# Attention kernel: set-up in groups, second audio in free buffers, first maxima by sixteen direct transfers

**Trace summary.** One profiled execution on the slowest core, in us unless ns is written; L12 is line 12 of the kernel. 1 busy time (PEld: TensorE's weight loads), 2 busy tenths in 40 slices (PEclk: granted clock), 3 DMA queues, 4 the chain that ended last, 5 costly groups with the idle time before them and its releaser, 6 DMA issues.

```text
span 807.9 us, 19761 instructions
## 1 busy us (share of the span) xinstructions
PE 782.9 (97%) x7517; PEld 532.1 (66%) x7517; DVE 634.2 (78%) x1379; ACT 587.1 (73%) x1109; POOL 344.5 (43%) x344
## 2 busy tenths in 40 slices
PE   5978999999999999999999999999999999999997
PEld 4845667666676667666766667666676666665553
DVE  6678889778987879787887879778897887779851
ACT  4712867787777877788677877778677877777685
POOL 7474421964149530775129630584317741020000
PEclk9875999999999999999999999999999999999999
DMA  4864667075642768146660857336680653514300
GB/s 150 191 94 64 115 128 125 2 108 159 99 79 29 114 149 136 20 72 146 107 121 2 125 147 118 55 48 96 152 142 9 91 105 58 97 26 70 62 5 14
DMA packets 49885, 73.28 MB, mean 91 GB/s; under 512 B 13160, under 2 KB 43384, under 8 KB 49792
## 3 DMA queue, kind: packets, MB, share of 16 engines
q1 hardware_dynamic: 49104, 72.03, 49.9%
q10 hardware_dynamic: 688, 0.00, 0.0%
HBM read 25.78 MB, written 6.87 MB: 40 GB/s over the span
## 4 chain that ended last, share of the span: by engine, by line
PE 91%; DVE 3%; DMA 3%; ACT 1%; issue 1%; SPq 1%; ACTq 0%
PE mixed L733 25%; PE found L709 22%; PE sides L417 18%; PE scores L685 13%; PE sides L628 3%; PE found L714 2%; PE sides L664 2%; PE sides L647 2%; PE sides L652 1%; DMA audio<-in_ctx 1%; DVE piece_max L892 1%; DMA text<-in_x 1%; PE sides L659 1%; DVE audio L427 1%; PE sides L640 1%
## 5 line engine op out<-in xcount | busy, mean ns | idle before, releaser
L892 DVE TENSOR_REDUCE piece_max<-found 128x1 f32<-128x512 f32 x768 | 500.5, 683 | 105.2 <-PE found L709 102.6
L859 ACT ACTIVATE probs<-scores 128x512 f32<-128x512 f32 x811 | 441.2, 597 | 157.7 <-PE scores L685 151.3
L685 PE MATMUL scores<-q_rows,k_rows 51*128 51x256 f32 x1622 | 314.6, 310 | 0.8 <-ACT probs L859 0.6
L709 PE MATMUL found<-k_rows,q_rows 51*128 51x512 f32 x768 | 293.5, 459 | 5.4 <-DVE piece_max L892 2.7
L709 PEld LDWEIGHTS found<-k_rows,q_rows 51*128 51x128 f32 x768 | 144.6, 189 | 132.3 <-DVE piece_max L892 95.6
L733 PE MATMUL mixed<-probs,v_rows 128*17 128x256 f32 x3328 | 223.2, 382 | 0.4 <-ACT probs L859 0.4
L685 PEld LDWEIGHTS scores<-q_rows,k_rows 51*128 51x128 f32 x1622 | 207.4, 185 | 7.3 <-ACT probs L859 3.7
L733 PEld LDWEIGHTS mixed<-probs,v_rows 128*17 128x17 f32 x3328 | 74.6, 96 | 69.7 <-ACT probs L859 1.6
L427 POOL TENSOR_SCALAR audio<-audio,mean_var,rstd 128x256 f32<-128x256 f32 x91 | 110.2, 1221 | 21.7 <-DVE rstd L1008 19.2
L1118 POOL TENSOR_TENSOR rstd<-var_eps,minus_half 128x13 f32<-128x13 f32 x8 | 19.6, 2456 | 151.6 <-DVE var_eps L992 151.6
L1154 POOL CAST audio_hi<-audio_t 128x512 fp32r<-128x512 f32 (+1 forms) x49 | 27.7, 565 | 89.7 <-ACT audio_t L809 89.7
(11 more groups left out here) (112 smaller groups left out, 771.1 us busy)
## 6 DMA issues: line engine op xcount, KB each, us to landing
k_rows<-k_parts SPq DMA_DIRECT2D x360, 100.1 KB
audio<-in_ctx SPq DMA_DIRECT2D x24, 512.0 KB, 5.1
q_rows<-q_scratch SPq DMA_DIRECT2D x48, 128.0 KB, 4.6
q_scratch<-q_parts SPq DMA_DIRECT2D x8, 512.0 KB, 7.1
k_rows<-v_rows SPq DMA_DIRECT2D x24, 100.1 KB
text<-in_x SPq DMA_DIRECT2D x8, 256.0 KB, 2.8
residual<-in_x SPq DMA_DIRECT2D x8, 256.0 KB, 4.0
out_dram<-result SPq DMA_DIRECT2D x8, 256.0 KB, 2.6
```

The lines of the kernel that those rows point to most:

```text
L685: mm = nc.tensor.matmul(score_bank(b, at)[:, T * j:T * (j + 1)], k_rows[first:first + ALL_ROWS, 2 * q + j, P * c:P * (c + 1)], q_rows[firs ...
L709: mm = nc.tensor.matmul(bank[:, 0:FIND], q_rows[rows, b % 2, pair, P * c:P * (c + 1)], k_rows[rows, pair, FIND * piece:FIND * (piece + 1)] ...
L859: nc.scalar.activation(probs[:, k % PROBS, 2 * T * half:2 * T * (half + 1)], score_bank(b, at), ACT.Exp)\
L892: last = nc.vector.tensor_reduce(piece_max[:, q % 2, row, piece:piece + 1], bank[:, 0:FIND], AX.X, ALU.max)
```

**Old kernel.**

| what | value |
|---|---|
| median of 3 runs | 809.11 us (808.71 to 810.8) |
| profiled execution, its own time | 810.05 us |
| its span | 807.9 us |
| TensorE (PE) busy | 782.9 us, 97% |
| VectorE (DVE) busy | 634.2 us, 78% |
| ScalarE (ACT) busy | 587.1 us, 73% |
| GpSimd (POOL) busy | 344.5 us, 43% |
| mean granted TensorE clock | 0.975 |

**Computes.**

```python
a = layer_norm(audio_kv, gamma, beta)
Q = split_heads(hidden_states @ Wq.T)          # 8 x 16 x 256 x 16
K = split_heads(a @ Wk.T)                      # 8 x 16 x 1601 x 16
V = split_heads(a @ Wv.T)
scores = einsum('bhtd,bhsd->bhts', Q, K) * scale
scores = where(mask, scores, -inf)
out = einsum('bhts,bhsd->bhtd', softmax(scores), V)
return hidden_states + tanh(gate) * (merge_heads(out) @ Wo.T)
```

**Change tried.** The set-up is rebuilt. The first audio is normalised in three groups (4, 4 and 5 pieces). TensorE and ScalarE follow one written order of units, and VectorE follows its own. The mask is loaded first. The second batch's audio goes into buffers that are free in the set-up (halves of `probs`, and `residual`, `result`, `attn`) and is normalised from there into `audio`. K's rows are counted by pairs of heads, with the mask's rows first, and a quad's search starts on its first pair. The maxima of the very first quad go from `neg_turned` into Q's rows by sixteen direct transfers instead of by the scratch. One link of the refinement of the inverse root is merged into another. The core of the diff:

```diff
+FIRST_ORDER = "QT0 QP0 QP1 XT0 XT1 XT2 XT3 XT4 XT5 XT6 K0 V0 V1 K1 V2 V3 K2 K3 V4 V5 V6 V7 V8 K4 K5 K6 K7 V9 V10 V11 V12".split()
+FIRST_AT = {f"{u[1]}{u[2]}": at for at, u in enumerate(UNITS) if u[3] == 1}
+FIRST_UNITS = [FIRST_AT[name] for name in FIRST_ORDER]
...
-HIGH_BY_ACT = 4
+FIRST_GROUPS = ((0, 4), (4, 8), (8, SC))
+SECOND_DMAS = -(-SC // 2)
...
-QUAD_DMAS = QUAD * len(K_ROWS) + 2
+PAIR_DMAS = (2 + 2 * len(K_ROWS), 2 * len(K_ROWS))
...
+        def wait_pair(eng, pair, times):
+            eng.wait_ge(pair_in[pair], DMA * PAIR_DMAS[pair % 2] * times)
+        def wait_quad(eng, q, times):
+            for pair in (2 * q, 2 * q + 1):
+                wait_pair(eng, pair, times)
...
+        def second_audio(g):
+            if g < PROBS:
+                return probs[:, g, DC * D:DC * D + 2 * D].rearrange("p (c d) -> p c d", d=D)
+            return (residual, result, attn)[g - PROBS][:, :, :]
+        def raw_audio(n, c):
+            return second_audio(c // 2)[:, c % 2, :] if n == 1 else audio[:, c, :]
+        def audio_loaded(n, c):
+            return (second_in[c // 2], DMA) if n == 1 else (audio_in[c // 4], DMA * (n if n > 1 else 1))
...
+        def load_second(sp):
+            for g in range(SECOND_DMAS):
+                if g < SECOND_DMAS - 1:
+                    sp.dma_start(second_audio(g), ctx[1, 2 * P * g:2 * P * (g + 1), :].rearrange("(c p) d -> p c d", p=P))\
+                      .then_inc(second_in[g], DMA)
+                else:
+                    sp.dma_start(second_audio(g)[0:SLAST, 0, :], ctx[1, (SC - 1) * P:S, :]).then_inc(second_in[g], DMA)
...
+            sp.dma_start(mask_u8[:, :], mask).then_inc(mask_in, DMA)
             load_audio(sp, 0, [0])
             load_weight(2)
             load_text(sp, 0)
             load_audio(sp, 0, range(1, AUDIO_DMAS))
-            sp.dma_start(mask_u8[:, :], mask).then_inc(mask_in, DMA)
-            for n in (0, 1, 3):
+            for n in (0, 1):
                 load_weight(n)
+            load_weight(3)
+            load_second(sp)
...
+                for par in range(2):
+                    row = TILE * par + MASK_ROW
+                    sp.dma_start(k_rows[row:row + 1, 2 * q:2 * q + 2, :].bitcast(F32),
+                                 bias_scratch[n:n + 1, :].unsqueeze(1).broadcast_to([1, 2, SPAD]))\
+                      .then_inc(pair_in[2 * q], DMA)
                 for j in range(QUAD):
                     frm = P // 2 * (q % 2) + HD * j
                     for row, part in K_ROWS:
                         first = TILE * (j % 2) + row
                         sp.dma_start(k_rows[first:first + HD, 2 * q + j // 2, 0:S].bitcast(F32),
                                      parts_of_k(n, q // 2)[frm:frm + HD, part, 0:S].bitcast(F32))\
-                          .then_inc(quad_in[q], DMA)
-                for par in range(2):
-                    row = TILE * par + MASK_ROW
-                    sp.dma_start(k_rows[row:row + 1, 2 * q:2 * q + 2, :].bitcast(F32),
-                                 bias_scratch[n:n + 1, :].unsqueeze(1).broadcast_to([1, 2, SPAD]))\
-                      .then_inc(quad_in[q], DMA)
+                          .then_inc(pair_in[2 * q + j // 2], DMA)
+            def load_first_neg():
+                sp.wait_ge(max_turned, 1)
+                for i in range(P // BLOCK):
+                    for part in range(NEGS):
+                        for par in range(2):
+                            frm = BLOCK * i + QUAD * TC * part + 2 * TC * par
+                            row = TILE * par + NEG_ROW + part
+                            sp.dma_start(q_rows[row:row + 1, 0, 0:2, :].bitcast(F32)
+                                           .rearrange("p h (c i t) -> p (h c) i t", c=TC, t=BLOCK)[:, :, i, :],
+                                         neg_turned[frm:frm + 2 * TC, :]).then_inc(first_neg_in, DMA)
 
             def load_neg(n, q):
 
+                if n == 0 and q == 0:
+                    load_first_neg()
+                    return
                 sp.wait_ge(max_turned, QUADS * n + q + 1)
-                wait(sp, neg_in[q], 2 * DMA * n)
+                wait(sp, neg_in[q], 2 * DMA * (n - (q == 0)))
...
+                    if b >= 0:
+                        load_audio(sp, b + 2)
...
+                if b == 0:
+                    sp.wait_ge(normed, 2 * SC)
...
+                    if b == 0 and q == 0:
+                        pe.wait_ge(first_neg_in, DMA * FIRST_NEGS)
+                    else:
+                        pe.wait_ge(neg_in[q], 2 * DMA * (b + (q > 0)))
...
                 if body_b == -1 and n == 0:
-                    pe.wait_ge(taken["MT"], 1)
+                    pe.wait_ge(taken["W"], 4)
                 if n == 0:
-                    pe.wait_ge(quad_in[q], DMA * QUAD_DMAS * (b + 1))
+                    wait_pair(pe, 2 * q, b + 1)
                     pe.wait_ge(q_in, DMA * Q_DMAS * (b + 1))
                     pe.wait_ge(q_cleared, 2 * (b + 1))
                 last = last_use(SEARCHES, at, FOUND_BANKS, body_b)
                 if last is not None:
                     _, lq, ln, d = SEARCHES[last[0]]
                     pe.wait_ge(found_taken, FINDS * (QUADS * (body_b + last[1] + d) + lq) + ln + 1)
+                if n == BIG_FINDS // 2:
+                    wait_pair(pe, 2 * q + 1, b + 1)
...
+            def setup():
+                transpose_mask()
+                transpose_weight(2)
+                for name in FIRST_ORDER:
+                    if name == "XT2":
+                        transpose_weight(0)
+                        transpose_weight(1)
+                    if name == "V4":
+                        pe.wait_ge(taken["MT"], 1)
+                        transpose_weight(3)
+                    kind, index, n, at = first_unit(name)
+                    free_side(-1, at)
+                    unit(kind, index, n, at)
+                pe.wait_ge(dve_ready, 1)
+            setup()
...
-                        for tile in (whole, audio_hi[:, i, to:to + width])[:2 if n == 0 and index < HIGH_BY_ACT else 1]:
+                        for tile in (whole, audio_hi[:, i, to:to + width])[:2 if n == 0 else 1]:
...
+                    if b == 0 and k == 0:
+                        act.wait_ge(normed, SC + 2 * PROBS)
...
+                take_mask()
+                take_weight(2, 1)
+                act.wait_ge(dve_ready, 1)
+                for name in FIRST_ORDER:
+                    if name == "XT2":
+                        take_weight(0, 2)
+                        take_weight(1, 3)
+                    if name == "V4":
+                        take_weight(3, 4)
+                    take(*first_unit(name))
...
+                    if quad == 1:
+                        dve.wait_ge(first_neg_in, DMA * FIRST_NEGS)
+                    elif quad > 1:
+                        lq, times = (quad - 1) % QUADS, (quad - 1) // QUADS + 1
+                        dve.wait_ge(neg_stored[lq], DMA * (times - (lq == 0)))
...
-                    if index >= HIGH_BY_ACT:
-                        whole, where = audio_places(index)
-                        nc.vector.tensor_copy(audio_hi[where], whole).then_inc(first_high, 1)
-                        dve.wait_ge(first_high, index - HIGH_BY_ACT + 1)
...
+                    nc.vector.scalar_tensor_tensor(t[1], var_eps[:, lo:hi], -0.5, t[0], ALU.mult, ALU.mult)\
+                        .then_inc(newton_chain, 1)
                 else:
-                    nc.vector.tensor_tensor(rstd[:, :], y, t[2], ALU.mult).then_inc(rstd_ready, 1)
-            def first_normalisation():
-                for c in range(SC):
-                    statistics(0, c)
-                    if c > 0:
-                        aggregate(0, c - 1)
-                aggregate(0, SC - 1)
-                add_eps(0)
-                split_weights()
-                for link in range(4):
-                    refine(0, link)
-                dve.wait_ge(rstd_ready, 1)
-                for c in range(SC):
-                    normalise(nc.vector, c)
+                    nc.vector.scalar_tensor_tensor(rstd[:, lo:hi], t[1], 1.5, y, ALU.add, ALU.mult)\
+                        .then_inc(rstd_ready, 1)
...
+            def setup():
...
+                first, second, third = groups_of(0)
+                gather(0, *first[1:])
+                add_eps(*first, first[2])
+                centre(*first)
+                gather(0, *second[1:])
+                add_eps(*second, second[2])
+                take(*first_unit("QP0"))
+                gather(0, *third[1:])
+                add_eps(*third, third[2])
+                take(*first_unit("QP1"))
+                centre(*second)
+                centre(*third)
+                take(*first_unit("XT0"))
+                take(*first_unit("XT1"))
+                split_weights()
+                take(*first_unit("XT2"))
+                take(*first_unit("XT3"))
+                take(*first_unit("K0"))
```

(213 more changed lines are left out.)

2 lines of the change are left out of this document (removed).

**After the run.** The kernel now needs 1.8% more time.

| what | before | after |
|---|---|---|
| median | 809.68 us (808.71 to 810.8, 4 runs) | 824.46 us (820.78 to 826.35, 4 runs) |
| ratio to before | | 1.0177, 95% interval 1.0136 to 1.0217 |
| profiled execution, its own time | 810.05 us | 826.35 us |
| its span | 807.9 us | 824.5 us |
| TensorE busy | 782.9 us | 787.7 us |

What follows compares the result with a forecast made beforehand. TensorE was taken as full in the steady state, the set-up before it as bound by the synchronous queue and transfers. 809.1 - 7.5 (earlier first search) + 0.8 (direct transfers) = 802.4 us; predicted 802.5 us, range 799 to 806.5.

Steps and rivals of the forecast that it cites:

- picture of what the old set-up waited for: Set-up before: second audio takes 11.88 us to land while K's rows are issued; TensorE waits 2.59 us, first search at 49.05 us.
- I expect the first four K splits to end near 32 us as before: Set-up: K splits keep their end near 32 us, so issue ends near 38 us and first search starts about 41.5 us.
- ScalarE's extra work and the order of units: Set-up K splits: ScalarE gets more of the first split and V units stand between K units; end still near 32 us.
- sixteen take about 4.5 us: Direct transfers of the first maxima: two small ones take 0.56 us of issue, so sixteen about 4.5 us; charged 0.5 to 1 us.
- 6.03 us, as forecast: Ten reductions after the first transposition: they take 6.03 us anyway, beside direct transfers that would let scores start after 6.3 us.
- The way to a slower kernel that the prediction named: Direct transfers at 0.78 us of issue each: TensorE waits some 8 us more, time about 812 us; chance of slower 0.07.
- only the time until it gets there can move: Whole kernel: TensorE is full in the steady state, so only the time before that can change.
- a gain for the first search: First search starts after the mask rows and six of twelve K transfers: about 5.9 us of issue instead of 10.6 us.
- The second audio no longer blocks: Set-up: second audio moves far ahead into free buffers, so VectorE's statistics and the fourth K split no longer wait for it.
- The searches' reductions keep their length: Searches: paced by VectorE, they keep their length.
- not 7.5 us: First search: forecast to start at about 41.5 us, 7.5 us earlier than before.

**Why the prediction was wrong.**

The prediction was 802.5 us, a gain; the kernel takes 824.46 us, where the kernel before took 809.68. The main cause is that GpSimd's fills of K's rows were moved beside VectorE's normalisation and held it up: with the fills moved out of its way alone, the kernel took 813.22 us. The prediction's picture of what the old set-up waited for was right, but it read only the engines that waited and not what the new order puts side by side.

- **The main step that failed: "I expect the first four K splits to end near 32 us as before".** After these splits, by which VectorE leaves K as a high and a low part, K's rows are issued. The splits ended at 45.0 us, where they had ended at 32.3 us. The change fills K's rows with ones on GpSimd right after the inverse roots, and so the four fills of 2.9 us fall on VectorE's normalisation. A piece of it that met a fill ended with it: four pieces took 2.45 to 3.46 us, where the free ones took 0.4. The nine pieces of the second and third group took 13.45 us. With the fills moved behind the normalisation alone, the nine took 3.08 us, the first search started at 43.5 us instead of 55.1, and the kernel gained 11 us. The prediction weighed ScalarE's extra work and the order of units, and had no term for GpSimd at all. It could have had one: in the kernel before, a cast of 0.17 us took 1.21 us and ended with a fill. The Trainium skill's page "SBUF — State Buffer" (section "Who interferes with whom") says that VectorE and GpSimd share one pair of SBUF ports by an exclusive lock, which VectorE's copies, casts and `tensor_scalar` can need in their fast modes, and that whoever comes second blocks fully. The trace agrees: pieces end with the fills, within 0.2 us. The same section says that a VectorE instruction with two SBUF inputs is not in conflict with a GpSimd instruction that only writes; the audio splits beside the fills kept 0.64 us.

- **"sixteen take about 4.5 us".** The prediction meant the issue of the sixteen direct transfers of the first maxima. They took 9.94 us, 0.57 to 0.66 each. The price was that of the two loads from DRAM, 0.28 each. A nearer row stood in the same timeline: the store of the same 128-partition tile, 0.59 us. So the transfers ended after VectorE's ten reductions (6.03 us, as forecast) and TensorE idled 4.93 us. With these maxima sent through the scratch in DRAM again, and nothing else changed, the kernel took 817.65 us. The way to a slower kernel that the prediction named, costly issues, was thus half right: 0.57 rather than 0.78 us each, and not the main cause.

- **"only the time until it gets there can move", that is, until TensorE is full: not so.** The mask's rows were moved ahead of K's in every batch. The prediction counted this as a gain for the first search; it did not ask what then stands just ahead of the next store. The store of the maxima then landed later, and at the first scores of the last quad six batches lost 0.3 to 1.8 us each: the lag against the kernel before grew by 4.8 us over the batches. With the mask's rows last again from the second batch on, it grew by 0.3 us, and the kernel took 820.45 us.

- **What held.** The second audio no longer blocks: its statistics run without a wait. The searches' reductions keep their length (14.44 us for the first 24). With all three causes taken away, the kernel took 803.53 us, ratio 0.9937 (0.9913 to 0.9962) to before: a gain of 5.4 us. That this lies near the forecast is in part luck. The first search then starts at 44.0 us, 5.0 us earlier than before and not 7.5 us; TensorE's projections, not K's rows, still end last ahead of it. And the first scores gain another 1 us that the prediction had not counted, since the cast of the maxima no longer meets a fill.

**What to carry to other kernels.**

When work on one engine is moved earlier, list what the other engines do in the new stretch, and above all whether a GpSimd fill comes to lie beside VectorE's casts and scalar operations, the two kinds that were held here: put long fills under VectorE work that the trace shows to be unaffected. Price an issue by the row whose access pattern is nearest, not whose size is, and multiply by the count on its queue. A reordering of transfers made for the start acts in every repetition; look at what now stands ahead of the next latency-bound transfer.

**What the runs showed of the hardware.**

The hold is not a slow-down by a factor but a wait to the end of the other instruction: a piece of 0.4 us took up to 3.46 us, a cast of 0.17 us took 1.21 us, and both ended within 0.2 us of a fill. Splits of 0.64 us beside the same fills kept their length. Issue time differs with the form of a transfer more than with its size: 0.27 us for a load of 4 KB from DRAM, 0.57 us for a direct one of 0.5 KB between rows of SBUF, some 0.7 us for 100 KB of K's rows. And a store of 16 KB lands later when it stands right behind twelve such K transfers than when two transfers of mask rows stand between: the issue that waits for it came 2.69 to 3.12 us after the store's own, against 1.99 to 2.55 us.
